# Graph attention block on one core: the segment maximum by scans on VectorE, one-hots compared on VectorE, one key product per tile, and a new order of the stages

## Chip, cores, metric

One core of one Trainium2 chip. The metric is the device time of one execution of the program in microseconds (us); times of single instructions are in ns. TensorE is called PE in the rows, VectorE DVE, ScalarE ACT, GpSimd POOL, the queue of SyncE SPq.

## What is computed

6250 nodes with 256 features; 206250 edges, sorted by destination (every node has one to itself). Graph attention, a linear-attention layer with its feed-forward part, and a mixture of eight experts follow each other. The change is in the graph attention:

```python
q = jnp.tanh(x @ Wq + bq)                       # 25 columns
k = x @ Wk + bk
w = jnp.sum(q[s] * k[d], axis=1) / d_k          # a score for each edge s -> d
wmax = jax.ops.segment_max(w, d, num_segments=N)
ew = jnp.exp(w - wmax[d])
denom = jax.ops.segment_sum(ew, d, num_segments=N)
alpha = ew / denom[d]
out = jax.ops.segment_sum(alpha[:, None] * x[s], d, num_segments=N)
```

Here x is the layer norm of the input. Behind it come `x + gnn(xn) + mix(xn)`, a layer norm, and `x + moe(...)` with the top two of eight experts; mix holds two layer norms of its own.

## The kernel before

The 6250 nodes are 49 blocks of 128 (NB). The edges of a block lie in a window of 36 tiles of 128 edges (CH), handled as six groups of six tiles (GT, NG) for keys and masks, and as nine of four (PT, NP) for the aggregation. Blocks with more edges than that, or edges that are not sorted, would go through a loop of further chunks, which does nothing with this input.

A setup normalizes the nodes, stores a table of rows (features, a one, q) and the keys in three bf16 parts. Then 49 steps run. Step s does three things side by side: the aggregation of block s (stages w0 to w8 on ScalarE, exp of mask plus bias; a0 to a8 on TensorE, four products each; mg, the merge on VectorE), the dense layers of block s-1 (q, att, o, x1T, f1a, f1b, f2a, f2b, xmT, lg, rt, h0 to h3, y0, y1), with the last experts of block s-2 (y2, y3 on TensorE, s2, s3 on VectorE), and the front of block s+1: its scores and maxima.

The front of a block before the change: SyncE spreads the destinations of 36 tiles over the 128 partitions (`spread_dst`, six transfers). ScalarE makes one-hots of them, nodes on partitions, by `Abs` and `Relu` (stages e0 to e5, L662 and L664). TensorE picks each edge's key by three products of 25 columns per tile (k0 to k5, L824). VectorE multiplies with the gathered q rows and reduces (L1200, L1203), and adds the score to a mask of 128 x 128 for each tile, keeping the maximum (L1212). The masks are made one tile at a time (L1186), most of them woven between dependent operations of a layer norm (`link_rest`) and of the router (`link_mask`). Behind the last group VectorE reduces (mx, L1222), TensorE transposes (mt, L830), VectorE takes the maximum and splits it in two bf16 parts, TensorE spreads it to the edges by 36 products of 2 columns (me, L835), and VectorE forms the bias of the exp.

GpSimd gathers the q and feature rows, 36 indirect transfers a block, a step ahead.

Every engine works through its own list of instructions in order. The order is written by hand: the string `ORDER` names the stages of a step, and each engine issues, of these stages, its own parts in that order. `AHEAD` and `FIRST` do it for the front of block 0 and for step 0, among the steps (+) of a first pass for the attention's keys and values. The stage f2b is, on TensorE, the second half of the second feed-forward product (L944), and on VectorE `norm_2_3`, two layer norms one behind the other (L1369 to L1375), whose result xm TensorE transposes in stage xmT (L892). `p_q` (stage q, L906) waits until s0, the addition of the first experts of the block ahead, is done; y2 waits for s1.

## Time and profile before

| | us |
|---|---|
| median of 3 runs | 2632.53 (2624.95 to 2636.48) |
| profiled execution, its own time | 2632.1 |
| span in the profile, first to last instruction | 2630.3 |
| TensorE busy | 2459.8 (94%) |
| TensorE weight loads busy | 2142.3 (81%) |
| VectorE busy | 2099.4 (80%) |
| ScalarE busy | 1703.8 (65%) |
| GpSimd busy | 1712.3 (65%) |
| granted clock of TensorE, mean | 0.99 of 2.4 GHz |

The span leaves 1.8 us of the execution's own time outside. An f32 product shows as two records in the rows; records of one line that follow each other are merged (x8 is four products). Ends of products are modelled, so that durations overlap the next start a little; the work is read from start to start.

### The profile page before, as it was taken

Reading aid. Unit: us, or ns where it says so; the run is one execution under the profiler, and the core shown is the slowest. Engines: PE = TensorE matmul, PEld = TensorE weight load, DVE = VectorE, ACT = ScalarE, POOL = GpSimd, SP = SyncE. Lnnn points to the kernel's source line nnn. Section 1 sums busy time; section 2 is a strip of 40 time slices with the busy share of each in tenths; the row PEclk is TensorE's granted clock in tenths of the full one; section 3 lists DMA queues with packets and bytes.
Section 4 is the critical chain, followed back from the end, with each engine's and each line's share of the span. In section 5 each row is a group of like instructions: output and inputs, shape, how many; then the busy total and the mean of one; then the engine's idle time right before and its main releaser. Section 6 shows DMA issues by size and latency. Waiting matters only on the chain.

```text
span 2630.3 us, 57829 instructions
## 1 busy us (share of the span) xinstructions
PE 2459.8 (94%) x19800; PEld 2142.3 (81%) x19801; DVE 2099.4 (80%) x8541; ACT 1703.8 (65%) x4394; POOL 1712.3 (65%) x1781
## 2 busy tenths in 40 slices
PE   6789999999999999999999999999999999999997
PEld 6455888888888888888888888888888888888886
DVE  6445888888888887888888888888887888888864
ACT  5354766766767666667667667676676676676753
POOL 1473677777776776777777767767766777777600
PEclk9989999999999999999999999999999999999998
DMA  8873455555455555555554554554554555555600
GB/s 259 266 257 110 138 141 151 152 143 167 140 142 162 142 146 152 141 148 159 143 163 140 142 162 139 142 161 141 145 159 137 145 161 143 156 146 141 162 12 5
DMA packets 213259, 391.92 MB, mean 149 GB/s; under 512 B 60569, under 2 KB 154913, under 8 KB 212449
## 3 DMA queue, kind: packets, MB, share of 16 engines
q0 software_dynamic: 84848, 257.04, 35.7%
q1 hardware_dynamic: 120144, 116.30, 14.2%
q10 hardware_dynamic: 7968, 14.83, 1.9%
q8 instruction: 159, 2.61, 0.4%
q14 instruction: 140, 1.14, 0.1%
HBM read 366.66 MB, written 21.35 MB: 148 GB/s over the span
## 4 chain that ended last, share of the span: by engine, by line
PE 35%; ACT 26%; DVE 23%; DMA 9%; SPq 4%; issue 3%; DVEq 0%; ACTq 0%
ACT weights L676 10%; DMA onehot_t<-dst_row 8%; PE bank_d L964 7%; PE bank_d L937 7%; PE bank_d L944 7%; ACT onehot_t L662 5%; ACT onehot_t L664 4%; PE bank_d L871 3%; DVE ln_small L1288 3%; DVE max_partial L1212 3%; PE bank_d L812 2%; ACT L720 2%; PE bank_agg L850 2%; ACT h_ff L720 2%; DVE ln_small L1289 2%
## 5 line engine op out<-in xcount | busy, mean ns | idle before, releaser
L572 POOL DMA_INDIRECT gathered_rows<-node_table,src_idx x1764 | 1704.5, 966 | 723.6 <-issue 551.0
L850 PE MATMUL bank_agg<-gathered_rows,weights 128*128 128x257 f32 x3528 | 808.5, 384 | 2.1 <-ACT weights L676 2.1
L850 PEld LDWEIGHTS bank_agg<-gathered_rows,weights 128*128 128x128 f32 x3528 | 670.9, 191 | 97.1 <-issue 2.4
L676 ACT ACTIVATE weights<-far_mask,exp_bias 128x128 f32<-128x128 bf16 x1764 | 544.4, 387 | 146.0 <-PE bank_agg L850 146.0
L1212 DVE SCALAR_TENSOR_TENSOR max_partial<-far_mask,scores,max_partial 128x128 f32<-128x128 bf16 x1470 | 409.7, 347 | 8.4
L964 PE MATMUL bank_d<-xn_t,w_expert 128*128 128x128 f32 x3136 | 384.1, 278 | 4.4 <-ACT h_ff L720 0.3
L1186 DVE TENSOR_SCALAR far_mask<-iota_b,dst_local 128x128 bf16<-128x128 bf16 x1764 | 381.8, 270 | 5.4 <-DVE dst_local L1173 0.2
L964 PEld LDWEIGHTS bank_d<-xn_t,w_expert 128*128 128x128 f32 x3136 | 363.0, 193 | 15.4 <-ACT h_ff L720 9.1
L662 ACT ACTIVATE onehot_t<-onehot_t,node_id 128x768 bf16<-128x768 int16 x294 | 272.8, 928 | 91.6 <-DMA onehot_t<-dst_row 91.6
L664 ACT ACTIVATE onehot_t<-onehot_t 128x768 bf16<-128x768 bf16 x294 | 247.9, 843 | 9.3
L824 PEld LDWEIGHTS bank_scores<-block_keys,onehot_t 128*128 128x128 bf16 x5292 | 173.4, 96 | 64.1 <-issue 54.7
L937 PE MATMUL bank_d<-xn_t,w_ff 128*128 128x128 f32 x1568 | 201.6, 282 | 25.3 <-ACT xn_t L691 25.3
L824 PE MATMUL bank_scores<-block_keys,onehot_t 128*128 128x25 bf16 x5292 | 177.6, 174 | 38.4 <-ACT onehot_t L664 38.1
L720 ACT ACTIVATE h_ff<-bank_d,col_vectors 128x128 f32<-128x128 f32 x588 | 162.4, 377 | 78.0 <-PE bank_d L964 77.4
L937 PEld LDWEIGHTS bank_d<-xn_t,w_ff 128*128 128x128 f32 x1568 | 184.3, 193 | 30.6 <-ACT xn_t L691 30.6
L871 PE MATMUL bank_d<-w_expert,h_ff 128*128 128x256 f32 x784 | 185.3, 379 | 0.0
L944 PE MATMUL bank_d<-w_ff,h_ff 128*128 128x256 f32 x784 | 181.1, 384 | 0.0
L691 ACT ACTIVATE xn_t<-bank_d 128x256 f32<-128x256 f32 x147 | 54.2, 369 | 166.0 <-PE bank_d L892 166.0
L944 PEld LDWEIGHTS bank_d<-w_ff,h_ff 128*128 128x128 f32 x784 | 145.0, 190 | 17.7
L871 PEld LDWEIGHTS bank_d<-w_expert,h_ff 128*128 128x128 f32 x784 | 141.5, 190 | 15.2
L706 ACT ACTIVATE h_ff<-bank_d,col_vectors 128x128 f32<-128x128 f32 x392 | 110.9, 365 | 33.1 <-PE bank_d L937 33.1
L1288 DVE TENSOR_SCALAR ln_small<-ln_small 128x1 f32<-128x1 f32 x441 | 120.1, 272 | 11.0
(200 smaller groups left out, 3085.7 us busy)
## 6 DMA issues: line engine op xcount, KB each, us to landing
onehot_t<-dst_row SPq DMA_DIRECT2D x294, 192.0 KB, 4.2
gathered_rows<-node_table,src_idx POOLq DMA_INDIRECT x1764, 2.9
own_rows<-node_table SPq DMA_DIRECT2D x49, 128.5 KB
block_x<-xn_turned SPq DMA_DIRECT2D x49, 128.0 KB
xn_t_loaded<-xn_turned SPq DMA_DIRECT2D x49, 128.0 KB
block_x<-in_xpad SPq DMA_DIRECT2D x49, 128.0 KB, 2.7
block_x<-node_table SPq DMA_DIRECT2D x49, 128.0 KB, 3.2
out<-result SPq DMA_DIRECT2D x49, 128.0 KB, 4.7
```

What stands on the lines that cost most here:

```text
L572: nc.gpsimd.indirect_dma_start(out=rows[:, par, j, :], out_offset=None, in_=table, in_offset=bass.IndirectOffsetOnAxis(ap=src_i[:, place, ...
L662: nc.scalar.activation(gap, group, ACT.Abs, bias=node_id[:, s:s + 1] if node is None else node).then_inc(G["gap"][0], 1)
L664: nc.scalar.activation(gap, gap, ACT.Relu, bias=1.0, scale=-1.0).then_inc(G["oh"][0], 1)
L676: ins = nc.scalar.activation(wgt[:, j % (RING * PT), :], farm[:, par, j, :], ACT.Exp, bias=ebias[:, par, j:j + 1])
L824: ins = pe.matmul(b_s[:, j * SM:(j + 1) * SM], onehot[:, g * GT + j, :], kcur[:, par, a * SM:(a + 1) * SM], start=(a == 0), stop=(a == 2))
L850: ins = pe.matmul(b_a[:, 0:AGG], wgt[:, j % (RING * PT), :], rows[:, par, j, 0:AGG], start=(j == 0), stop=(j == CH - 1))
L871: ins = pe.matmul(b_y[p][:, e * D:(e + 1) * D], hex_[p][:, e, m, :], s_e2[:, 2 * p + e, m, :], start=(m == 0), stop=(m == 1))
L937: ins = pe.matmul(b_d[1 + half][:, m % 4 * P:(m % 4 + 1) * P], s_w1[:, c, m * P:(m + 1) * P], xt[:, c, :], start=(c == 0), stop=(c == 1))
L944: ins = pe.matmul(b_d[0][:, 0:D], hff[:, m, :], s_w2[:, m, :], start=(m == 0), stop=(m == FC - 1))
L964: ins = pe.matmul(b_d[1 + p % 2][:, (2 * e + m) * P:(2 * e + m + 1) * P], s_e1[:, 2 * p + e, c, m * P:(m + 1) * P], xt[:, c, :], start=(c ...
L1186: return v.tensor_scalar(farm[:, par, j, :], iota_b[:, :], dloc[:, j:j + 1], -BIG, ALU.not_equal, ALU.mult)
L1212: ins = v.scalar_tensor_tensor(mx[:, k, :], farm[:, par, j, :], score[:, j:j + 1], mx[:, k, :], ALU.add, ALU.max)
```

## The change

The program keeps its stages; the front is made anew.

- **One-hots**: ScalarE's two passes go. VectorE compares the spread destinations of six tiles with the partition's node number in one operation (`compare`, stages e0 to e5). The one-hots have two buffers, and the destinations are fetched two blocks ahead in one transfer.
- **Keys**: the three parts and three more columns (the node's own score in three parts) stand side by side, and one product of 78 columns per tile gives them (`keys`), in two PSUM banks by turns. VectorE multiplies 450 elements a group with the q rows and reduces 75 at a time (`group_scores`); a small reduction gives the own score.
- **Masks**: one buffer in place of two, made six tiles at a time in one two-input compare (`mask`, stages f0 to f5); ScalarE's exp scales them by -BIG.
- **Maximum**: the maxima per tile go. The scores of all 36 tiles are transposed once (g1), scanned forwards and backwards within rows with a break between segments, the ends are scanned over the rows (g2), carried back (g3, two scans more), and transposed back (g4), where the bias is formed. The spread of the shift (36 products) goes.
- **Merge**: the own score's share is worked out of the aggregate, which has a 258th column (stages mg and mh); accumulator and own rows have one buffer in place of two.
- **Order**: `ORDER`, `AHEAD` and `FIRST` are new, and nothing is woven into the layer norm and the router any more.
- The setup also looks whether destinations descend anywhere (two passes over 1664 elements on VectorE, one product).

```diff
-ORDER = """xt t0 q qphi w0 y2 w1 e0 s2 att y3 w2 s3 a0 attT nb t1 k0 e1 w3 a1 o w4 t2 a2 w5 e2 a3 w6 a4 c x1T w7 t3
-           e3 k1 f1a k2 f1b k3 f2a t4 f2b e4 a5 w8 a6 a7 a8 t5 e5 mg k4 xmT lg h0 rt h1 k5 h2 y0 cT mx h3 mt cb2 s0
-           y1 s1 me""".split()
...
+ORDER = """q qphi w0 y2 w1 s2 att y3 w2 s3 br e0 a0 attT e1 w3 a1 k0 o w4 a2 e2 w5 a3 k1 w6 a4 x1T w7 a5 f1a e3 k2 f1b w8 f2a
+           e4 k3 f2b a6 f0 a7 f1 k4 a8 e5 mg k5 xmT f2 lg mh h0 g1 rt f3 h1 h2 g2 f4 y0 cT h3 g3 f5 cb2 s0 y1 g4 s1""".split()
...
+        farm = sb("far_mask", [P, CH, P], BF16)
+        onehot = sb("onehot_t", [P, 2, CH, P], BF16)
...
+                sp.dma_start(spread[par], dst_row[0:1, bass.ds(edge, CH * P)].broadcast_to([P, CH * P])).then_inc(
+                    G["dst"][place], 16)
...
-            def onehots(s, G, g, node=None):
...
-                nc.scalar.activation(gap, group, ACT.Abs, bias=node_id[:, s:s + 1] if node is None else node).then_inc(G["gap"][0], 1)
-                act.wait_ge(G["gap"][0], at(G["gap"], s, g + 1))
-                nc.scalar.activation(gap, gap, ACT.Relu, bias=1.0, scale=-1.0).then_inc(G["oh"][0], 1)
...
-                    ins = nc.scalar.activation(wgt[:, j % (RING * PT), :], farm[:, par, j, :], ACT.Exp,
-                                               bias=ebias[:, par, j:j + 1])
+                    ins = nc.scalar.activation(wgt[:, j % (RING * PT), :], farm[:, j, :], ACT.Exp,
+                                               bias=ebias[:, par, j:j + 1], scale=-BIG)
...
+                    pe.wait_ge(G["ku"][0], at(G["ku"], s, g - 1))
                 for j in range(GT):
-
-                    for a in range(3):
-                        ins = pe.matmul(b_s[:, j * SM:(j + 1) * SM], onehot[:, g * GT + j, :],
-                                        kcur[:, par, a * SM:(a + 1) * SM], start=(a == 0), stop=(a == 2))
+                    ins = pe.matmul(b_s[g % 2][:, j * KEYS:(j + 1) * KEYS], onehot[:, par, g * GT + j, :], kcur[:, par, :],
+                                    start=True, stop=True)
                 ins.then_inc(G["ke"][0], 1)
...
+            def turn_scores(s):
+                pe.wait_ge(M["sc"][0], at(M["sc"], s))
+                pe.transpose(t_scores, score[:, :], identf[:, :]).then_inc(M["t1"][0], 1)
+
+            def turn_ends(s):
+                pe.wait_ge(M["f0"][0], at(M["f0"], s))
+                pe.transpose(t_ends[0], fwd[:, P - 1:P], identf[0:CH, 0:CH])
+                pe.transpose(t_ends[1], bwd[:, 0:1], identf[0:CH, 0:CH]).then_inc(M["t2"][0], 1)
...
+            link(v.tensor_tensor(descends, dn[:, 0:NT], dn[:, 1:NT + 1], ALU.is_gt))
+            v.tensor_reduce(cols[:, 8:9], descends, AX.X, ALU.max).then_inc(s_desc, 1)
...
+            def mask(g, G, replaced=None):
+                tiles = slice(g * GT, (g + 1) * GT)
+                if replaced is not None:
+
+                    dve.wait_ge(M["w"][0], at(M["w"], replaced, (g * GT + GT - 1) // PT + 1))
+                v.tensor_tensor(farm[:, tiles, :], iota_b[:, :].unsqueeze(1).broadcast_to([P, GT, P]),
+                                dloc[:, tiles].unsqueeze(2).broadcast_to([P, GT, P]), ALU.not_equal).then_inc(G["far"][0], 1)
+
+            def compare(s, par, place, h, node, G, g):
+                dve.wait_ge(G["dst"][place], h * 16 + 16)
+                if G is V:
+                    fence(dve)
...
+                v.tensor_scalar(onehot[:, par, g * GT:(g + 1) * GT, :].rearrange("p a b -> p (a b)"),
+                                spread[par][:, g * GT * P:(g + 1) * GT * P], node, None, ALU.is_equal).then_inc(G["oh"][0], 1)
+
...
+            def group_scores(s, par, place, h, G, g, link):
+                dve.wait_ge(G["ke"][0], at(G["ke"], s, g + 1))
+                dve.wait_ge(G["gat"][place][g], h * G["landed"] + G["landed"])
+                tiles = slice(g * GT, (g + 1) * GT)
+                found = b_s[g % 2][:, 0:GT * KEYS].rearrange("p (t k) -> p t k", t=GT)
+                if G is M:
+                    v.tensor_reduce(start[:, tiles], found[:, :, 3 * SM:KEYS], AX.X, ALU.add)
+                v.tensor_tensor(prod, found[:, :, 0:3 * SM].rearrange("p t (a k) -> p t a k", a=3),
+                                rows[:, par, tiles, CQ:CQ + SM].unsqueeze(2).broadcast_to([P, GT, 3, SM]),
+                                ALU.mult).then_inc(G["ku"][0], 1)
+                dve.wait_ge(G["ku"][0], at(G["ku"], s, g + 1))
+                ins = v.tensor_reduce(score[:, tiles], pflat[:, :].rearrange("p (t k) -> p t k", t=GT), AX.X, ALU.add)
+                if G is M and g == NG - 1:
...
+                tick, wait, link, close = chain_of(dve, M["chain"], s)
+
+                def tile_scans():
+                    dve.wait_ge(M["t1"][0], at(M["t1"], s))
+                    link(v.tensor_tensor_scan(fwd[:, :], brk[:, 0:P], t_scores, -BIG, ALU.add, ALU.max))
+                    v.tensor_tensor_scan(bwd[:, ::-1], brk[:, 1:P + 1][:, ::-1], fwd[:, ::-1], -BIG, ALU.add,
...
+                                         ALU.max).then_inc(M["rs"][0], 1)
+
+                def carried_scans():
+                    dve.wait_ge(M["t3"][0], at(M["t3"], s))
+                    link(v.tensor_copy(cin[:, :], t_carry))
+                    link(v.tensor_tensor_scan(fwd[:, :], brk[:, 0:P], t_scores, cin[:, 0:1], ALU.add, ALU.max))
+                    v.tensor_tensor_scan(bwd[:, ::-1], brk[:, 1:P + 1][:, ::-1], fwd[:, ::-1], cin[:, 1:2], ALU.add,
...
-                    link_rest(v.tensor_tensor(y1, b_d[1][:, 0:D], y1, ALU.add))
-                    _, r = layer_norm(tick, wait, link_rest, y1, 0, x1, rv[:, R_G1:R_G1 + D])
+                    link(v.tensor_tensor(y1, b_d[1][:, 0:D], y1, ALU.add))
+                    _, r = layer_norm(tick, wait, link, y1, 0, x1, rv[:, R_G1:R_G1 + D])
```

**TensorE, from the second feed-forward product to the experts' first** (bank_scores<-block_keys is a key group, bank_agg the aggregation, L892 and L936 the transposes of xm, L954 and L998 the router). Before:

```order
L944 MATMUL bank_d<-w_ff,h_ff 128x256 x8
L850 MATMUL bank_agg<-gathered_rows,weights 128x257 x16
L824 MATMUL bank_scores<-block_keys,onehot_t 128x25 x18
L892 MATMUL bank_d<-ident_f,block_rows 128x128 x2
L954 MATMUL bank_d<-w_router,xn_t 128x8 x2
L964 MATMUL bank_d<-xn_t,w_expert 128x128 x16
L824 MATMUL bank_scores<-block_keys,onehot_t 128x25 x18
```

And after the change:

```order
L848 MATMUL bank_scores<-block_keys,onehot_t 128x78 x6
L988 MATMUL bank_d<-w_ff,h_ff 128x256 x4
L894 MATMUL bank_agg<-gathered_rows,weights 128x258 x8
L848 MATMUL bank_scores<-block_keys,onehot_t 128x78 x6
L894 MATMUL bank_agg<-gathered_rows,weights 128x258 x4
L848 MATMUL bank_scores<-block_keys,onehot_t 128x78 x6
L936 MATMUL bank_d<-ident_f,block_rows 128x128 x2
L998 MATMUL bank_d<-w_router,xn_t 128x8 x2
L1008 MATMUL bank_d<-xn_t,w_expert 128x128 x8
```

Of four aggregation groups behind the product three are left, and two key groups stand among and behind them, the last right ahead of the transposes; one key group has come between the halves of the product. The last key group stood behind 16 expert products before.

**VectorE, from the end of norm_2_3 on** (L1373 and L1467 write xm). Before:

```order
L1373 TENSOR_SCALAR block_rows<-block_rows,ln_small 128x256 [waits d_dve_chain]
L1375 TENSOR_TENSOR block_rows<-block_rows 128x256 [waits d_xm_ready]
L1253 SCALAR_TENSOR_TENSOR aggregate<-own_rows,softmax_cols,bank_agg 128x257 [waits m_old_scale_ready,m_weights_used,m_own_loaded0]
L1200 TENSOR_TENSOR score_products<-bank_scores,gathered_rows 128x150 [waits m_rows_gathered1_4,m_keys_spread]
L1203 TENSOR_REDUCE scores<-score_products 128x6 [waits m_keys_used]
L1212 SCALAR_TENSOR_TENSOR max_partial<-far_mask,scores,max_partial 128x128 [waits m_dve_chain]
L1212 SCALAR_TENSOR_TENSOR max_partial<-far_mask,scores,max_partial 128x128 x5
L1379 TENSOR_REDUCE router_small<-bank_d 128x1 [waits d_logits_ready]
```

And after:

```order
L1467 TENSOR_SCALAR block_rows<-block_rows,ln_small 128x256 [waits d_dve_chain]
L1469 TENSOR_TENSOR block_rows<-block_rows 128x256 [waits d_xm_ready]
L1242 TENSOR_TENSOR far_mask<-iota_b,dst_local 128x768 [waits m_weights_ready] x2
L1258 TENSOR_REDUCE start_scores<-bank_scores 128x6 [waits m_rows_gathered1_4,m_keys_spread]
L1259 TENSOR_TENSOR score_products<-bank_scores,gathered_rows 128x450
L1263 TENSOR_REDUCE scores<-score_products 128x6 [waits m_keys_used]
L1249 TENSOR_SCALAR onehot_t<-onehot_t,node_id 128x768 [waits m_dst_spread1,m_dve_chain]
L1313 TENSOR_SCALAR softmax_cols<-bank_agg 128x1 [waits m_weights_used]
L1314 RECIPROCAL softmax_cols<-softmax_cols 128x1 [waits m_self_gap_chain]
L1316 TENSOR_TENSOR softmax_cols<-bank_agg,softmax_cols 128x1 [waits m_self_gap_chain]
L1258 TENSOR_REDUCE start_scores<-bank_scores 128x6 [waits m_rows_gathered1_5,m_keys_spread]
```

Behind the layer norms stand two masks, a key group and then the one-hot of group 5 (L1249), for which the last key group on TensorE waits.

**VectorE, from the router's last operation to the addition of the first experts** (L1281 to L1289 are scans of the rows and of the tiles, L1405 is s0). Before:

```order
L1395 TENSOR_TENSOR router<-router 128x8 [waits d_dve_chain]
L1186 TENSOR_SCALAR far_mask<-iota_b,dst_local 128x128 x3
L1200 TENSOR_TENSOR score_products<-bank_scores,gathered_rows 128x150 [waits m_rows_gathered1_5,m_keys_spread,d_combine_ready]
L1203 TENSOR_REDUCE scores<-score_products 128x6 [waits m_keys_used]
L1212 SCALAR_TENSOR_TENSOR max_partial<-far_mask,scores,max_partial 128x128 [waits m_dve_chain]
L1212 SCALAR_TENSOR_TENSOR max_partial<-far_mask,scores,max_partial 128x128 x5
L1222 TENSOR_REDUCE max_rows<-max_partial 128x128 [waits m_dve_chain]
L1226 TENSOR_REDUCE softmax_cols<-bank_max 128x1 [waits m_max_transposed]
L1227 TENSOR_TENSOR softmax_cols<-softmax_cols,self_scores 128x1 [waits m_dve_chain]
```

And after:

```order
L1489 TENSOR_TENSOR router<-router 128x8 [waits d_dve_chain]
L1242 TENSOR_TENSOR far_mask<-iota_b,dst_local 128x768 [waits m_weights_ready,d_combine_ready]
L1281 SCALAR_TENSOR_TENSOR carry_rows<-tile_of_one_segment,bank_max 1x36 [waits m_tile_ends_turned]
L1282 SCALAR_TENSOR_TENSOR carry_rows<-tile_of_one_segment,bank_max 1x36
L1242 TENSOR_TENSOR far_mask<-iota_b,dst_local 128x768 [waits m_weights_ready]
L1287 COPY carry_cols<-bank_max 36x2 [waits m_carries_turned]
L1288 SCALAR_TENSOR_TENSOR forward_max<-segment_breaks,carry_cols,bank_max 36x128 [waits m_dve_chain]
L1289 SCALAR_TENSOR_TENSOR backward_max<-segment_breaks,carry_cols,forward_max 36x128 [waits m_dve_chain]
L1242 TENSOR_TENSOR far_mask<-iota_b,dst_local 128x768 [waits m_weights_ready]
L1500 TENSOR_TENSOR block_rows<-bank_d,block_rows 128x256 [waits d_combine_b2_ready]
L1405 SCALAR_TENSOR_TENSOR block_rows<-bank_d,router,block_rows 128x256 [waits d_expert_y_ready,d_dve_chain]
L1405 SCALAR_TENSOR_TENSOR block_rows<-bank_d,router,block_rows 128x256 [waits d_dve_chain]
```

The last key group, the maxima and their reduction have left this place; masks and scans stand there.

## Rows read from the trace of the kernel before

**Rows 1.** Busy time of each engine in a stretch, then clock, DMA share, GB/s.
```profile
300.00:2550.00 2250.00, 2157.22 (x18135) 1913.90 (x18134) 1889.39 (x7782) 1526.83 (x3967) 1580.55 (x1636) 1.00 0.52 146
```
**Rows 2.** The products of line 906 (stage q): ns min/median/max, first and last start.
```profile
L906 PE MATMUL bank_d<-xn_t_loaded,w_mix_q x392: 273/275/552, 261.5 to 2577.1; 128*128 128x128 f32 x196
```
**Rows 3.** TensorE in order of time: start, us, line, tiles, xcount, idle before.
```profile
1204.96 7.10 PE L850 MATMUL bank_agg<-gathered_rows,weights 128*128 128x257 f32 x32
1211.89 0.60 PE L824 MATMUL bank_scores<-block_keys,onehot_t 128*128 128x25 bf16 x18
1212.35 0.42 PE L892 MATMUL bank_d<-ident_f,block_rows 128*128 128x128 f32 x2
...
1226.22 1.04 PE L835 MATMUL bank_max<-shift_parts,onehot_t 128*128 128x2 bf16 x36
1227.12 1.14 PE L906 MATMUL bank_d<-xn_t_loaded,w_mix_q 128*128 128x128 f32 x8
...
1234.93 0.60 PE L824 MATMUL bank_scores<-block_keys,onehot_t 128*128 128x25 bf16 x18 [0.47 <-ACT onehot_t L664]
...
1244.62 2.05 PE L937 MATMUL bank_d<-xn_t,w_ff 128*128 128x128 f32 x16 [0.54 <-ACT xn_t L691]
...
1252.82 7.10 PE L850 MATMUL bank_agg<-gathered_rows,weights 128*128 128x257 f32 x32
```
**Rows 4.** VectorE in order of time, the same step, columns as in rows 3.
```profile
1205.16 0.42 DVE L1369 TENSOR_TENSOR block_rows<-bank_d,block_rows 128x256 f32<-128x256 f32 x1 [1.19 <-PE bank_d L944]
...
1212.33 0.48 DVE L1253 SCALAR_TENSOR_TENSOR aggregate<-own_rows,softmax_cols,bank_agg 128x257 f32<-128x257 f32 x1
...
1215.58 0.16 DVE L1384 RECIPROCAL router_small<-router_small 128x1 f32<-128x1 f32 x1 [0.43 <-ACT router L712]
...
1218.71 0.58 DVE L1186 TENSOR_SCALAR far_mask<-iota_b,dst_local 128x128 bf16<-128x128 bf16 x3
...
1225.30 0.41 DVE L1407 TENSOR_TENSOR block_rows<-bank_d,block_rows 128x256 f32<-128x256 f32 x1
...
1226.78 1.00 DVE L1298 SCALAR_TENSOR_TENSOR block_rows<-bank_agg,router,block_rows 128x256 f32<-128x256 f32 x2
...
1233.66 2.10 DVE L1186 TENSOR_SCALAR far_mask<-iota_b,dst_local 128x128 bf16<-128x128 bf16 x12
```
**Rows 5.** VectorE's instructions by form, 1000 to 1500 us: busy us, mean ns | idle.
```profile
L1186 DVE TENSOR_SCALAR far_mask<-iota_b,dst_local 128x128 bf16<-128x128 bf16 x360 | 77.8, 265 | 1.1
...
L1200 DVE TENSOR_TENSOR score_products<-bank_scores,gathered_rows 128x150 f32<-128x150 f32 x63 | 19.6, 311 | 10.8 <-PE bank_scores L824 10.8
L1203 DVE TENSOR_REDUCE scores<-score_products 128x6 f32<-128x150 f32 x63 | 19.5, 309 | 2.2
...
L1222 DVE TENSOR_REDUCE max_rows<-max_partial 128x128 f32<-128x768 f32 x10 | 14.9, 1488 | 0.3
...
L1356 DVE TENSOR_TENSOR block_rows<-bank_d,block_rows 128x256 f32<-128x256 f32 x10 | 4.2, 425 | 7.8 <-PE bank_d L926 7.8
...
L1385 DVE TENSOR_SCALAR router<-router,router_small 128x8 f32<-128x8 f32 x10 | 2.3, 226 | 0.0
```
**Rows 6.** ScalarE's one-hot passes, page of the profile, costliest groups: busy, mean ns | idle.
```profile
L662 ACT ACTIVATE onehot_t<-onehot_t,node_id 128x768 bf16<-128x768 int16 x294 | 272.8, 928 | 91.6 <-DMA onehot_t<-dst_row 91.6
```
**Rows 7.** TensorE in order of time, last blocks, columns as in rows 3.
```profile
2564.70 5.60 PE L964 MATMUL bank_d<-xn_t,w_expert 128*128 128x128 f32 x48
...
2606.75 0.69 PE L892 MATMUL bank_d<-ident_f,block_rows 128*128 128x128 f32 x2 [6.88 <-DVE block_rows L1373]
...
2608.78 7.10 PE L964 MATMUL bank_d<-xn_t,w_expert 128*128 128x128 f32 x48
```
**Rows 8.** TensorE in order of time, first pass for keys and values.
```profile
144.91 3.78 PE L812 MATMUL bank_d<-block_rows,block_x 128*128 128x512 f32 x4 [2.99 <-DMA block_x<-xn_turned]
```
**Rows 9.** Busy time of each engine behind that gap, columns as in rows 1.
```profile
145.00:150.00 5.00, 5.00 (x26) 2.66 (x26) 1.21 (x4) 0.79 (x3) 3.78 (x5) 0.50 1.00 399
```
**Rows 10.** VectorE's pass over 1664 elements in the setup, by form.
```profile
L1051 DVE TENSOR_REDUCE gathered_rows<-onehot_t 128x13 f32<-128x1664 int32 x1 | 1.9, 1887 | 4.2 <-DMA onehot_t<-in_dst_n 4.2
```

518 lines of the change are left out of this document (263 added, 255 removed).

## Prediction

> **What bounds the kernel now.** I read, in this order, the busy times of the long middle, the instructions of TensorE and of VectorE in one step in order of time, the groups of instructions by form for prices, and last the stretches where TensorE is not covered. From 300 to 2550 us TensorE is busy 2157 of 2250 us and VectorE 1889 [rows 1]. A step (one block of 128 nodes) is 48.24 us: the first product of each of 49 blocks starts from 261.5 to 2577.1 us, 48 steps apart [rows 2]. The step that I walk through runs from 1204.96 to 1252.82, 47.86 us [rows 3]. TensorE works through it nearly without a gap, so it is the bound. Its gaps are small: 0.47 us ahead of a key product whose one-hot ScalarE had not ready and 0.54 us ahead of the feed-forward product for its transposed input [rows 3]. VectorE is nearly as full, and what counts is where in a step TensorE waits for it.
>
> I cut the step at three starts of TensorE: **A**, from the q product (1227.12) to the end of the second feed-forward product (1252.82), 25.70 us; **B**, from there to the transposes of xm (1204.96 to 1212.35), 7.39 us; **C**, from there to the next q product (1212.35 to 1227.12), 14.77 us. In B VectorE does two layer norms (norm_2_3), from 1205.16 to 1212.33, 7.17 us [rows 4], and TensorE covers them with four aggregation groups, 32 records in 6.93 us, and one key group, 0.46 us [rows 3]. The cover is exact to 0.1 us. That is the place to watch.
>
> **The change, part by part.** *TensorE's work.* 108 key products of 25 columns become 36 of 78. Six groups of 0.46 us (1211.89 to 1212.35) cost 2.76 us a step. A group of six wide products I price at 0.27 us: the old 18 products give 25 ns each, whatever they do; bounds 0.15 us (six at the old pace) and 0.46 us (no gain), 0.27 being 78 columns at the pace of the aggregation's 257 in 217 ns for four passes, with a margin. That saves 1.1 us. The 36 products that spread the shift go, 0.90 us (1226.22 to 1227.12), and one transpose of 0.2 us; six small transposes in four places come, 0.6 us by the row of L892 (0.24 us a pair, 1212.35). Net -1.6 us of work a step. The 258th column is below 0.1 us.
>
> *ScalarE* loses 294 Abs of 928 ns (843 ns for each Relu behind it), some 10 us a step [rows 6]; I count it at nothing but the 0.47 us wait on TensorE, for ScalarE is busy 1527 of 2250 us [rows 1] and none of its other results comes late. SyncE sends one spread where there were six, two blocks ahead, and one load of own rows behind the merge of the block ahead; both land a stage or more before they are read. GpSimd's gathers stay as they are.
>
> *VectorE*, prices by form [rows 5]. Gone: 36 masks (12 in 2.10 us, so 0.175 each [rows 4], 6.3 us), the 36 maxima, the reduction of 1.49 us, the chain to the shift. New: six *masks of six tiles* (768 elements, a two-input compare). The two-input rows of 150 and 256 elements take 311 and 425 ns, so 1.08 ns an element: 0.97 us, some 0.87 from start to start, as each mask row of 265 ns takes 175. If two elements went at a time, 0.56. I take 0.87, since no two-input row goes faster. Six *one-hot compares* (768, one input, 16 bit): the mask row takes 265 ns for 128, the 8-element row with a scalar column 226, so 0.33 ns an element: 0.47 us; at 1.08 ns it would be 0.96. I take 0.47, as the operation is the same as the mask's. *Key groups*: the product and the reduction of 150 elements (311 and 309 ns) become 450, 0.62 each, and a small reduction comes ahead: 1.41 us a group with its waits. *Scans* on 36 x 128: by the two-input rows 0.29 us; by the slowest row per element, the reduction of 768 in 1.49, 0.38, and 0.42 with a scalar column. I take the upper end, for in a scan each element needs the one ahead of it. In sum VectorE's work falls by 2 to 3 of some 40 us a step, but masks no longer fill the gaps of the layer norm and the router.
>
> The Trainium skill, *Vector Engine (DVE) Microarchitecture Reference*, section "Performance modes", says that a two-input operation of 2-byte operands ran at one element a cycle where one element is read 16 times in a row. That speaks against this change's masks, which could else go two at a time; a step would be 1.2 us shorter without it. The Trainium skill, *DVE: opcode table, instruction layouts, handler registers and perf-mode slots*, section "Datapath and trigger behaviour", has the built-in scan at half throughput; with the two-input row in its place C would be 0.3 us shorter. No row here shows a scan or such a mask.
>
> *Order, the largest term.* Of the one-hots, e5 now stands on VectorE behind norm_2_3, the masks f0 and f1 and the key group k4; on TensorE k5, which waits for e5, stands ahead of the transposes of xm, and one aggregation group has gone from B to A.
>
> **Stretch A**: 25.70, +1.73 for one aggregation group more (8 records of 217 ns), -0.76 for four cheaper key groups, -0.6 and -0.7 for the two waits with their latency (one-hots come early; a5 stands under the evacuation of x1), and +0.5, since y2 needs the bank that s1 frees, and three operations of g4 stand ahead of s1. That is 25.9. The other meetings have cover: norm_1, no longer woven with masks, has a2, a3, k1 and a4 on TensorE beside it, 5.5 us for some 4; if one of these were gone, x1T would wait too.
>
> **Stretch B**: 0.20 to VectorE's start and 7.17 for norm_2_3 (the same two rows), f0 and f1 1.74, k4 1.41, e5 0.47, k5 on TensorE 0.3: 11.3 us. TensorE has three groups and k4, 5.5 us, to cover 11.0: it stands for some 5.5 us in every step. So B is +3.9.
>
> **Stretch C**: TensorE's work is 1.3 us less. But VectorE's queue from e5 to s0, for which q waits, is: self gap 0.55 (three like the reciprocal's 0.16 and waits), k5 1.41, f2 0.87, logits 0.16, merge 0.4, g1 0.9 (two scans), router 2.75 (3.13 with nine masks woven in, 1215.58 to 1218.71), f3 0.87, g2 0.45, f4 0.87, g3 1.1, f5 0.87, cb2 and s0 1.48 (1225.30 to 1226.78) [rows 4], in sum 12.6, and it must wait some 0.5 us for the transposed scores and 2 us for the carries, which stand behind h3 on TensorE. C comes to 15.0, +0.2.
>
> Sum: 25.9 + 11.3 + 15.0 = 52.2, **+4.3 us a step**.
>
> *The clock.* In the last block the same two layer norms stand uncovered: TensorE idles 6.88 us, and then the 48 records of the expert product take 7.10 us where 5.60 was the rule, and the transposes ahead of them 0.69 in place of 0.42 [rows 3, 7]: at least 1.8 us lost. An idle stretch of 2.99 us ahead of 144.91 was followed by granted clock 0.50, the 1.2 GHz level, too [rows 8, 9]. A stall of 5.5 us lies between the two. The bounds are 0 and 2.5 us a step; I take 1.3, as part of the loss falls into waits that are there anyway and not every stall need do it.
>
> 47 steps (1 to 47; the last has no front, and step 0 its own order) at +5.6 give +263. *Setup*: two more passes of VectorE over 1664 elements, 1.89 us each by L1051 [rows 10], ahead of the statistics: +3.7; the one-hots of two blocks in place of one are fetched while the DMA engines are at 0.9 and more: 1.18 MB at the 399 GB/s seen there [rows 9], +3. The forecast is 2632.1 (the profiled execution: span 2630.3 and 1.8 around it) + 263 + 7 = **2902 us**. The median of the runs, 2632.5, is the same within 0.4.
>
> **Rivals.** (1) *TensorE's work decides, faster.* If VectorE's queue were ahead at every meeting, a step would lose the 1.6 us of work and the waits of 1.3 us: 2632 - 47 x 2.9 = 2496. For it: TensorE is the bound now. Against it: the stretch from the feed-forward product to e5 would have to be below 5.5 us, and norm_2_3 alone takes 7.2. It decides only from there. Chance 0.04. (2) *The layer norm alone shows*: masks, k4 and e5 cost next to nothing behind it. B is then 7.7, and the step 25.9 + 7.7 + 14.0 = 47.6 or about nothing, 2625 to 2640; they would have to take 0.3 in place of 3.6 us. 0.04. (3) *The stall without the clock's fall*: +4.3 a step, 2841. 0.20. (4) *VectorE is the bound all through*: compares and scans at their high ends, so that A too waits for it; e5 is 0.5 later, and six compares add 2.9 us to a queue that has some 8 us of waits in this walk: a step of some 55 with the clock's loss, 2940 to 2990. For it: no row shows a compare of 768. Against it: e0 to e4 fall where VectorE waits. 0.15. The forecast as priced has 0.57.
>
> **Numbers.** The range takes in (3), (4) and the bounds of the mask (0.4 each for f0, f1, f5, -1.2 a step, -56) and of the clock (+56): 2785 to 2985. About 0.5% is what a measurement of this kernel can tell: faster 0.05 (rival 1 and a little of rival 2), same 0.03, slower 0.92.
>
> **What would show it.** TensorE idles 4 to 6 us ahead of the last key group of each step, released by VectorE's one-hot compare; the granted clock dips in each step; compares near 0.47, masks near 0.95, products and reductions near 0.62, scans 0.3 to 0.45 us; the key products 0.27 us a group. I am wrong if TensorE does not stand there, if the step is below 48.2 us, or if the time comes from the setup.

## The result, and the profile after

| | before | after |
|---|---|---|
| median, us | 2634.29 (4 runs, 2624.95 to 2636.48) | 2939.83 (4 runs, 2939.03 to 2943.66) |
| ratio | 1 | 1.117 (95%: 1.1141 to 1.12) |
| span of the profile, us | 2630.3 | 2937.4 |
| mean step, us | 48.24 | 54.48 |

The changed kernel is 11.7% slower; forecast was 2902, so 38 us of the loss were missed. The first view is the products of stage q (their line is L950 now), then one long stretch (columns as in [rows 1]).

```profile
L950 PE MATMUL bank_d<-xn_t_loaded,w_mix_q x392: 272/275/423, 269.8 to 2885.0; 128*128 128x128 f32 x196
```
```profile
300.00:2860.00 2560.00, 2216.58 (x13432) 1941.98 (x13432) 1849.86 (x5652) 1100.88 (x3428) 1621.35 (x1641) 0.91 0.47 128
```

First starts from 269.8 to 2885.0 are 48 steps of 54.48 us, against [rows 2]. So +6.24 us x 48 = 299.5, +8.3 ahead of the first q (261.5 before) and 0.8 less behind the last, in sum the 307.1 by which the spans differ. TensorE, busy 0.96 of the stretch in [rows 1], is busy 0.87 now, at a mean clock of 0.91. It idles more, and it is slower where it works.

TensorE in one step, in order of time (start, us, line, tiles, xcount, idle before):

```profile
1253.84 1.16 PE L950 MATMUL bank_d<-xn_t_loaded,w_mix_q 128*128 128x128 f32 x8 [0.84 <-DVE block_rows L1405]
```
```profile
1279.42 3.64 PE L894 MATMUL bank_agg<-gathered_rows,weights 128*128 128x258 f32 x16
1282.90 0.37 PE L848 MATMUL bank_scores<-block_keys,onehot_t 128*128 128x78 bf16 x6
1283.11 1.98 PE L894 MATMUL bank_agg<-gathered_rows,weights 128*128 128x258 f32 x8
1290.56 0.57 PE L848 MATMUL bank_scores<-block_keys,onehot_t 128*128 128x78 bf16 x6 [5.47 <-DVE onehot_t L1249]
1290.92 0.67 PE L936 MATMUL bank_d<-ident_f,block_rows 128*128 128x128 f32 x2
1292.07 1.02 PE L998 MATMUL bank_d<-w_router,xn_t 128*128 128x8 f32 x4 [0.47 <-ACT xn_t L717]
1292.94 3.76 PE L1008 MATMUL bank_d<-xn_t,w_expert 128*128 128x128 f32 x16
...
1302.88 1.95 PE L1008 MATMUL bank_d<-xn_t,w_expert 128*128 128x128 f32 x16
...
1308.44 1.16 PE L950 MATMUL bank_d<-xn_t_loaded,w_mix_q 128*128 128x128 f32 x8 [0.84 <-DVE block_rows L1405]
```

Cut as in the prediction: A, from q (1253.84) to the end of the second feed-forward product (1279.42), is 25.58 us; B, to the transposes of xm (1290.92), 11.50; C, to the next q (1308.44), 17.52; in sum 54.60. Against [rows 3] A is -0.12, B +4.11, C +2.75. The fourth row of the second fence is the wait: group 5's key product stands 5.47 us, released by VectorE's compare.

VectorE over the same pause, in order of time, same columns:

```profile
1279.69 0.42 DVE L1463 TENSOR_TENSOR block_rows<-bank_d,block_rows 128x256 f32<-128x256 f32 x1 [0.51 <-PE bank_d L988]
...
1286.60 0.42 DVE L1469 TENSOR_TENSOR block_rows<-block_rows 128x256 f32<-128x256 f32 x1
1286.95 1.82 DVE L1242 TENSOR_TENSOR far_mask<-iota_b,dst_local 128x768 bf16<-128x768 bf16 x2
1288.68 0.17 DVE L1258 TENSOR_REDUCE start_scores<-bank_scores 128x6 f32<-128x18 f32 x1
1288.77 0.62 DVE L1259 TENSOR_TENSOR score_products<-bank_scores,gathered_rows 128x450 f32<-128x450 f32 x1
1289.42 0.62 DVE L1263 TENSOR_REDUCE scores<-score_products 128x6 f32<-128x450 f32 x1
1290.08 0.42 DVE L1249 TENSOR_SCALAR onehot_t<-onehot_t,node_id 128x768 bf16<-128x768 int16 x1
```

It never rests there: the two layer norms (1279.69 to 1286.95), masks f0 and f1, the read of k4, and only then e5, on which TensorE waits. The clock in the same stretch (busy times of the engines, then granted clock, DMA share, GB/s):

```profile
1283.00:1285.00 2.00, 2.00 (x15) 1.52 (x12) 1.79 (x7) 0.00 (x0) 1.69 (x2) 1.00 0.45 109
...
1288.00:1290.00 2.00, 0.00 (x0) 0.00 (x0) 1.97 (x4) 0.00 (x0) 1.54 (x2) 0.50 0.28 73
1290.00:1297.00 7.00, 5.97 (x31) 5.52 (x32) 3.56 (x12) 2.49 (x6) 5.48 (x6) 0.50 0.45 120
...
1298.00:1308.00 10.00, 9.60 (x66) 8.06 (x64) 7.13 (x23) 5.17 (x15) 7.71 (x8) 1.00 0.40 111
```

The pause itself begins at full clock; from inside it until 1297 the granted clock is 0.50, the 1.2 GHz level. TensorE's work behind the pause takes longer, nearly double where it is dense: the 16 records of h0 (1292.94) take 3.76 us, 16 records of the same form at 1302.88 take 1.95.

VectorE's new instructions by form, 1000 to 1500 us (busy us, mean ns | idle before):

```profile
L1242 DVE TENSOR_TENSOR far_mask<-iota_b,dst_local 128x768 bf16<-128x768 bf16 x54 | 50.1, 942 | 0.3
L1263 DVE TENSOR_REDUCE scores<-score_products 128x6 f32<-128x450 f32 x56 | 34.8, 622 | 1.9
L1259 DVE TENSOR_TENSOR score_products<-bank_scores,gathered_rows 128x450 f32<-128x450 f32 x56 | 34.5, 616 | 0.0
L1249 DVE TENSOR_SCALAR onehot_t<-onehot_t,node_id 128x768 bf16<-128x768 int16 x55 | 22.8, 429 | 1.3
```

And one of the scans, all of its 49 instances (ns min/median/max, first and last start):

```profile
L1275 DVE TENSOR_TENSOR_SCAN forward_max<-segment_breaks,bank_max x49: 401/411/413, 176.3 to 2826.0; 36x128 f32<-36x128 f32 x49
```

Mask 942 ns (forecast 0.97 us), product and reduction 616 and 622 (0.62), compare 429 (0.47), scan 411 (0.42). The scans that start from a column, L1288 and L1289, take 472 and 477, above the 0.42 and outside the 0.3 to 0.45 that were to be seen.

### The profile page after: what moved, and what is told of

Read it like the earlier page. It is cut to its first block, busy times and chain, and to the rows that moved or that the text cites. A ratio compares the mean times of both kernels' runs of the same rounds, so it can differ in the third digit from the quotient of the medians.

```text
span 2937.4 us, 44706 instructions
## 1 busy us (share of the span) xinstructions
PE 2503.8 (85%) x14755; PEld 2155.5 (73%) x14756; DVE 2046.9 (70%) x6252; ACT 1243.7 (42%) x3806; POOL 1751.3 (60%) x1782
## 3 DMA queue, kind: packets, MB, share of 16 engines
q8 instruction: 119, 1.95, 0.3%
## 4 chain that ended last, share of the span: by engine, by line
PE 69%; DVE 25%; issue 3%; DMA 2%; ACT 1%; SPq 0%; DVEq 0%; ACTq 0%
PE bank_agg L894 18%; PE bank_d L1008 16%; PE bank_d L981 6%; PE bank_d L915 6%; PE bank_d L988 6%; DVE far_mask L1242 4%; PE bank_agg L915 3%; DVE block_rows L1405 3%; DVE ln_small L1395 3%; PE bank_d L838 3%; PE bank_scores L848 2%; DVE ln_small L1396 2%; PE bank_d L998 2%; PE bank_d L970 2%; PE bank_d L936 2%
## 5 line engine op out<-in xcount | busy, mean ns | idle before, releaser
L606 POOL DMA_INDIRECT gathered_rows<-node_table,src_idx x1764 | 1742.9, 988 | 965.6 <-issue 546.2
L894 PE MATMUL bank_agg<-gathered_rows,weights 128*128 128x258 f32 x3528 | 834.0, 384 | 2.9 <-ACT weights L701 2.9
L1008 PE MATMUL bank_d<-xn_t,w_expert 128*128 128x128 f32 x3136 | 482.2, 322 | 0.0
L1008 PEld LDWEIGHTS bank_d<-xn_t,w_expert 128*128 128x128 f32 x3136 | 467.9, 238 | 9.0
L848 PE MATMUL bank_scores<-block_keys,onehot_t 128*128 128x78 bf16 x1764 | 119.7, 209 | 264.5 <-DVE onehot_t L1249 256.7
L848 PEld LDWEIGHTS bank_scores<-block_keys,onehot_t 128*128 128x128 bf16 x1764 | 101.5, 103 | 318.1 <-DVE onehot_t L1249 275.6
L1242 DVE TENSOR_TENSOR far_mask<-iota_b,dst_local 128x768 bf16<-128x768 bf16 x294 | 273.2, 943 | 2.0 <-DVE router L1489 0.3
L708 ACT ACTIVATE softmax_cols<-softmax_cols 128x1 f32<-128x1 f32 x49 | 9.9, 203 | 611.9 <-DVE softmax_cols L1316 611.9
L1258 DVE TENSOR_REDUCE start_scores<-bank_scores 128x6 f32<-128x18 f32 x294 | 50.9, 173 | 229.3 <-PE bank_scores L848 229.3
L1263 DVE TENSOR_REDUCE scores<-score_products 128x6 f32<-128x450 f32 x294 | 182.8, 622 | 10.0
L1259 DVE TENSOR_TENSOR score_products<-bank_scores,gathered_rows 128x450 f32<-128x450 f32 x294 | 181.2, 616 | 0.0
L717 ACT ACTIVATE xn_t<-bank_d 128x256 f32<-128x256 f32 x147 | 56.3, 383 | 186.0 <-PE bank_d L936 186.0
```

Of the source, the lines that this page charges most:

```text
L606: nc.gpsimd.indirect_dma_start(out=rows[:, par, j, :], out_offset=None, in_=table, in_offset=bass.IndirectOffsetOnAxis(ap=src_i[:, place, ...
L848: ins = pe.matmul(b_s[g % 2][:, j * KEYS:(j + 1) * KEYS], onehot[:, par, g * GT + j, :], kcur[:, par, :], start=True, stop=True)
L894: ins = pe.matmul(b_a[:, 0:n], wgt[:, j % (RING * PT), :], rows[:, par, j, 0:n], start=(j == 0), stop=(j == CH - 1))
L1008: ins = pe.matmul(b_d[1 + p % 2][:, (2 * e + m) * P:(2 * e + m + 1) * P], s_e1[:, 2 * p + e, c, m * P:(m + 1) * P], xt[:, c, :], start=(c ...
L1242: v.tensor_tensor(farm[:, tiles, :], iota_b[:, :].unsqueeze(1).broadcast_to([P, GT, P]), dloc[:, tiles].unsqueeze(2).broadcast_to([P, GT, ...
L1259: v.tensor_tensor(prod, found[:, :, 0:3 * SM].rearrange("p t (a k) -> p t a k", a=3), rows[:, par, tiles, CQ:CQ + SM].unsqueeze(2).broadca ...
```

## Experiments

All times are medians, with the ratio to the kernel before on the same chip; steps are means over 48, from the first and last start of q. The kernels ran on several chips, on which the kernel before took 2616 to 2634 us. Steps can be compared across them all the same: A, which seven of the kernels (after, e5_early, masks_early, warm, e5_mg, warm22, e5_mg_lg) have in common, takes 25.59 us in 46 of the 48 steps of each. Single steps are shown below; where other steps differ, the text says so. Every kernel but warm, warm22 and narrow changes the string `ORDER` alone. Theory Q, mine: what a step loses is VectorE's queue ahead of e5, and the half clock that TensorE's pause brings. Its rivals: only the queue counts (N); VectorE is full and any order would do the same (V). A customer of VectorE's queue is an operation on another engine that waits for something in it.

| kernel | us | ratio, 95% | step, us |
|---|---|---|---|
| after | 2939.8 | 1.114 to 1.120 | 54.48 |
| e5_early | 2901.3 | 1.107 to 1.112 | 53.65 |
| masks_early | 2832.2 | 1.080 to 1.085 | 52.20 |
| warm | 2975.3 | 1.133 to 1.139 | 55.12 |
| woven | 2744.8 | 1.044 to 1.052 | 50.60 |
| e5_mg | 2810.0 | 1.069 to 1.073 | 51.72 |
| warm22 | 2820.4 | 1.073 to 1.077 | 51.98 |
| woven2 | 2582.0 | 0.983 to 0.986 | 46.92 |
| narrow | 2987.2 | 1.137 to 1.140 | 55.36 |
| e5_mg_lg | 2750.0 | 1.048 to 1.053 | 50.48 |
| woven3 | 2583.2 | 0.984 to 0.988 | 47.00 |
| woven4 | 2560.6 | 0.978 to 0.981 | 46.52 |

### e5_early: one compare moved

```diff
-e4 k3 f2b a6 f0 a7 f1 k4 a8 e5 mg k5 xmT f2 lg mh h0
+e4 e5 k3 f2b a6 f0 a7 f1 k4 a8 mg k5 xmT f2 lg mh h0
```

> Theory Q (group 5's key product waits for compare e5, which stands on VectorE behind norm_2_3, two masks and group 4's read; TensorE's pause of 5.47 us then halves its clock for some 10 us): with e5 alone moved ahead of norm_2_3, group 5's keys start as soon as group 4 is read or sooner, TensorE's longest pause at that place falls to the wait for norm_2_3 itself (about 1.5 to 2 us), B goes from 11.5 to about 7.5, the half clock mostly goes and C falls by 2 to 2.5: step 48 to 48.5 instead of 54.5, time 2610 to 2670 us. Rival N (the queue but no clock loss worth the name): B falls and C stays, step 50.4, about 2740 us. Rival V (VectorE has no room in the step whatever the order): the same wait turns up elsewhere, 2880 us or more.

2901 is in V's range, and far from those of Q and N: of a step of 54.48 only 0.83 us went, and the wait turned up elsewhere, as V said. That the order can't help is what masks_early and woven2 refute. TensorE at the place (columns as above):

```profile
1269.52 0.37 PE L848 MATMUL bank_scores<-block_keys,onehot_t 128*128 128x78 bf16 x6
1271.22 0.44 PE L936 MATMUL bank_d<-ident_f,block_rows 128*128 128x128 f32 x2 [1.32 <-DVE block_rows L1467]
1275.78 1.02 PE L998 MATMUL bank_d<-w_router,xn_t 128*128 128x8 f32 x4 [4.13 <-ACT xn_t L717]
```

Group 5's keys no longer wait, and the layer norm's own wait is 1.32 us, near the 1.5 to 2 of Q. But the logits then wait 4.13 us, and 1.32 + 4.13 is the old 5.47. ScalarE, one step earlier, shows why:

```profile
1221.57 0.20 ACT L708 ACTIVATE softmax_cols<-softmax_cols 128x1 f32<-128x1 f32 x1 [12.50 <-DVE softmax_cols L1316]
1221.67 0.37 ACT L717 ACTIVATE xn_t<-bank_d 128x256 f32<-128x256 f32 x1
```

ScalarE's copy of xm transposed (L717) stands behind the self weight of mg (L708), and that waits for VectorE's self gap (L1316), behind f0, f1 and k4 on VectorE. One queue had two customers. The row of a wait names only the releaser that came last; taking it away uncovers the other. The half clock stays too (h0 still 3.76, in every fourth step 3.4).

### masks_early: the queue made shorter

```diff
-w7 a5 f1a e3 k2 f1b w8 f2a e4 k3 f2b a6 f0 a7 f1 k4 a8 e5
+w7 a5 f1a e3 f0 k2 f1b w8 f2a e4 f1 k3 f2b a6 a7 k4 a8 e5
```

> Only masks f0 and f1 are moved ahead (f0 behind e3, f1 behind e4), e5 stays. Theory Q: the queue ahead of e5 loses 2 x 0.87 = 1.74 us, the pause goes from 5.47 to about 3.7 us, and if the clock falls a little later and for less long, step 52 to 52.8: 2815 to 2860 us. If the clock falls by the same amount: 52.8, 2855 us. Rival V (no room on VectorE ahead of norm_2_3): the masks push k3 and norm_2_3 later by as much as they give back, 2920 to 2950 us.

2832, in the range of Q. The pause went from 5.47 to 3.70, by the 1.77 us that two masks take (0.87 each was priced), so f0 and f1 found room in A (25.59 us as before) and V falls. The step fell 2.28. The other 0.5 is in C, whose work is the same: 17.01 us in the mean where it was 17.48, with a granted clock of 0.85 in place of 0.81. This shorter cut gained more than e5_early, since it is ahead of both customers.

### warm and warm22: the clock by itself

No wait is taken away; products without a reader fill the pause, in all steps but the first two.

```diff
             def keys(s, par, G, g, warm=0):
+                for i in range(warm):
+                    pe.matmul(b_e[:, 0:P], s_e1[:, 0, 0, 0:P], s_e1[:, 0, 1, 0:P], start=True, stop=True)
                 pe.wait_ge(G["oh"][0], at(G["oh"], s, g + 1))
...
```

> The kernel after with 40 products of 128 columns without a reader ahead of group 5's key product, in the pause (40 x 0.12 = 4.8 us of the 5.47), in every step but the first two. No wait goes. Theory Q says the clock loss behind the pause is worth 2 to 2.5 us a step: windows of 1 us behind the pause read 1.00, C goes from 17.5 to about 15, time 2815 to 2845 us. If the clock's loss is the 1.3 us of the forecast: about 2875 us. Rival N (clock not on the path): 2930 to 2945 us, or longer if the products overrun the pause.

2975, outside every range, though N had allowed for an overrun. I had priced a product as one record, and it is two passes, two records of 0.113 us: 40 products took 9.09 us and overran the pause by more than they gave. Yet C, from xmT to q, was 15.06 where it had been 17.52, so N fails here too. With 22:

> The kernel warm with 22 products in place of 40: in the trace of warm each of them took 0.227 us in two passes, so the 40 took 9.09 us and overran the pause of 5.47 by 3.6; 22 take 5.0 us and fit. Theory Q, by warm's own stretch from xmT to q (15.06 us against 17.52): the clock stays at 1.00, B stays 11.3 to 11.5, C is 15.1, step 52.0: 2805 to 2830 us. If warm's clock was kept by the longer run of products and not by filling the pause: C 16 to 17.5, 2860 to 2940 us.

2820, as Q said. TensorE, and then the stretch behind the pause:

```profile
1241.99 5.07 PE L845 MATMUL bank_extra<-w_expert 128*128 128x128 f32 x44
1247.62 0.39 PE L851 MATMUL bank_scores<-block_keys,onehot_t 128*128 128x78 bf16 x6 [0.56 <-DVE onehot_t L1252]
1247.84 0.41 PE L939 MATMUL bank_d<-ident_f,block_rows 128*128 128x128 f32 x2
1248.73 0.61 PE L1001 MATMUL bank_d<-w_router,xn_t 128*128 128x8 f32 x4 [0.47 <-ACT xn_t L718]
1249.20 2.03 PE L1011 MATMUL bank_d<-xn_t,w_expert 128*128 128x128 f32 x16
...
1262.89 1.16 PE L953 MATMUL bank_d<-xn_t_loaded,w_mix_q 128*128 128x128 f32 x8 [0.84 <-DVE block_rows L1408]
```
```profile
1249.00:1255.00 6.00, 5.87 (x52) 5.67 (x52) 4.99 (x20) 3.88 (x11) 4.63 (x5) 1.00 0.40 110
```

VectorE's compare comes when it came before; only TensorE was kept at work. The clock is 1.00, h0 takes 2.03 in place of 3.76, C (1247.84 to 1262.89) is 15.05 in place of 17.52, the mean step 51.98 in place of 54.48. **The half clock costs 2.5 us a step** here, 120 us of the kernel's time (111 by the two ratios to the kernel before). That is 40% of the 6.24; rival N falls.

### woven: first try at an order without the pause

```diff
-a0 attT e1 w3
+a0 e1 attT w3
...
-w7 a5 f1a e3 k2 f1b w8 f2a e4 k3 f2b a6 f0 a7 f1 k4 a8 e5 mg k5 xmT f2
+w7 f1a e3 f0 k2 f1b w8 e4 f1 f2a k3 e5 f2 f2b a5 a6 a7 a8 k4 mg xmT k5
...
-g3 f5 cb2 s0 y1 g4 s1
+g3 cb2 s0 y1 s1 g4 f5
```

> Order alone: e5, f0, f1 and f2 stand in VectorE's idle stretches of the feed-forward part, aggregation group a5 goes back behind f2b as cover for norm_2_3, g4 goes behind s1, f5 last. Theory Q: no pause of over 2 us is left, B 7 to 7.5, C 14.5 to 15, A 25 to 25.7 (a5's 0.7 us leaves it): step 46.5 to 48, 2540 to 2625 us, at or under the time of the kernel before. Rival V (VectorE's 39.5 us of work with its chains sets the step): masks in A delay norm_1's or relu's chain, step 50 or more, 2720 us or more.

2745: above Q's range, and in V's. But the place was again mg ahead of xmT: the logits waited 2.18 us for ScalarE's copy, and h0 ran at half clock (3.35 us here, 3.76 in most steps). V's condition was that masks delay the work in A; A took 24.3 us, so they did not, and this range of V was reached without V. I should have read ScalarE's queue before I moved VectorE's.

### e5_mg and e5_mg_lg: customer after customer

```diff
-e4 e5 k3 f2b a6 f0 a7 f1 k4 a8 mg k5 xmT f2 lg mh h0
+e4 e5 k3 f2b a6 f0 a7 f1 k4 a8 k5 xmT mg f2 lg mh h0
```

> The kernel after with e5 ahead of norm_2_3 and, beyond e5_early, the mark mg (VectorE's self gap and ScalarE's self weight) behind xmT in place of ahead of k5 and xmT. Theory Q2 (in e5_early the pause of 5.47 us became 1.34 + 4.13 us, since ScalarE's self weight, queued ahead of its copy of xmT, waits for mg on VectorE behind f0, f1 and k4): the 4.13 us go to about 0.5, the logits come 1.0 us behind xmT, B with that wait 8 us; a pause of 1 to 1.5 us is left ahead of g1's turn, since k4 and k5 stand behind two masks. Step 50 to 50.7: 2715 to 2760 us. Rival C (the copy of xmT waits for something else): the 4 us stay, 2890 us or more. Rival V (VectorE full): the 4 us move to g1 and the router whole, 2850 us or more.

The 4.13 us went to 0.47, which settles mg, but 2810 is 50 us more than Q2 had. A third wait had come up, 2.16 us ahead of h2, for ScalarE's gelu of h0; and the pauses of 1.31 and 0.47 us still brought the half clock (h0 3.58 us in this step). ScalarE's side:

```profile
1243.43 0.20 ACT L708 ACTIVATE softmax_cols<-softmax_cols 128x1 f32<-128x1 f32 x1 [4.44 <-DVE softmax_cols L1316]
1244.37 0.27 ACT L738 ACTIVATE router<-bank_d,router_small 128x8 f32<-128x8 f32 x1 [0.74 <-DVE router_small L1473]
...
1244.74 1.28 ACT L746 ACT_TABLE_LOAD   x1
1246.04 2.17 ACT L746 ACTIVATE h_ff<-bank_d,col_vectors 128x128 f32<-128x128 f32 x8
```

The gelu stands behind the logits' exp, and that behind VectorE's maximum of the logits (L1473), queued behind two masks, two reads, mg and f2.

The clock is another matter here. The two pauses are the same in every step, yet h0 takes 3.3 us or more in 26 of the first 47 steps and 2.03 in 21. C is 18.75 us in both kinds, since the steps at full clock wait ahead of g1 instead, for the scores of group 5:

```profile
1138.35 0.29 PE L864 MATMUL bank_max<-ident_f,scores 128*36 128x128 f32 x1 [1.46 <-DVE scores L1263]
```

So half clock ahead of a wait cost nothing. In eight steps of the second kind, this one among them, the clock fell behind the wait ahead of h2 instead (granted 0.50 from 1144 to 1146), and C was 20.3: there it cost 1.6 us.

```diff
-f1 k4 a8 k5 xmT mg f2 lg mh h0
+f1 k4 a8 xmT lg k5 mg f2 mh h0
```

> The kernel e5_mg with group 5's keys and their read (k5) moved behind the logits, so that on VectorE the logits' maximum stands ahead of k5, mg and mask f2. Theory Q3 (the 2.16 us that TensorE waits in e5_mg ahead of h2 for ScalarE's h_ff go back to the same VectorE queue: ScalarE's exponential of the logits, and behind it the table load of 1.28 us and the gelu of h0, wait for VectorE's maximum, which stands behind two masks, two groups' reads, mg and f2): the maximum comes 2.4 us earlier, the 2.16 us go: step 51.7 to 49.5, 2695 to 2725 us. Rival T (ScalarE's table load and gelu themselves are what h2 waits for): 2795 to 2815 us.

2750, between the two: the wait ahead of h2 is 1.07 in place of 2.16, and C is 17.74 in nearly all steps. The wait ahead of g1, 1.34 us, is not new: e5_mg has it too in its steps at full clock, and here too it stands only in some. Half of what Q3 named was the maximum; the other half was something else, and I looked for it in woven3.

### woven2, woven3, woven4: the queue spread over the step

woven2 against after:

```diff
-w7 a5 f1a e3 k2 f1b w8 f2a e4 k3 f2b a6 f0 a7 f1 k4 a8 e5 mg k5 xmT f2 lg mh h0 g1 rt
+w7 f1a e3 f0 k2 f1b w8 e4 f2a e5 k3 f1 f2b a5 a6 a7 a8 k4 k5 xmT lg mg mh h0 g1 f2 rt
...
-g3 f5 cb2 s0 y1 g4 s1
+g3 cb2 s0 y1 s1 g4 f5
```

> Order alone: e5, f0 and f1 in VectorE's idle stretches ahead of norm_2_3, f2 behind g1, a5 back behind f2b as cover, mg behind xmT and the logits, g4 behind s1, f5 last. Theory Q2: norm_2_3 starts 0.5 us behind f2b, B 7.5 to 8, the logits 1 us behind xmT, no pause of over 1.5 us, the granted clock at 0.99 or more, A 24.5 to 25.3, C 14.5 to 15.3: step 47 to 48, 2565 to 2615 us, about the kernel before or under it. Rival V (VectorE's work sets the step once the waits are gone): step 49.5 to 50.5 as in woven, 2690 us or more.

2582: in the range of Q2, and under the kernel before by 1.6%. The granted clock is 0.99, and VectorE, 0.84 busy (1839 of 2200 us), did not hold it; V is out as the reason for the kernel after.

woven3 against woven2:

```diff
-w7 f1a e3 f0 k2 f1b w8 e4 f2a e5 k3 f1 f2b a5 a6 a7 a8 k4 k5 xmT lg mg mh h0
+w7 k2 f1a e3 f0 f1b w8 e4 f2a e5 k3 f1 f2b a5 a6 a7 a8 k4 xmT lg k5 mg mh h0
```

> The kernel woven2 with two changes of order: k5 behind the logits as in e5_mg_lg, and k2 behind x1T (group 2's keys cover a part of the 0.47 us wait for ScalarE's copy). Theory Q3: the 1.04 us ahead of h2 go and 0.2 us ahead of the feed-forward: step 46.9 to 45.7, 2515 to 2545 us, 3% under the kernel before, against its 48.2 us a step. Rival V (by now VectorE, busy 0.84 of the time in woven2, holds the step): 2570 to 2590 us, with the waits at g2 or g3 instead.

2583, no gain: V's number, though not V's waits, for none came up at g2 or g3. k2, moved up, waited 0.47 us for its own compare. And most of the wait ahead of h2 stayed, 0.85 us in most steps (1.07 in this one) where woven2 had 1.04. ScalarE:

```profile
1252.04 0.19 ACT L738 ACTIVATION_READ_ACCUMULATOR router<-bank_d,router_small 128x1 f32 x1
1253.64 0.20 ACT L708 ACTIVATE softmax_cols<-softmax_cols 128x1 f32<-128x1 f32 x1 [1.40 <-DVE softmax_cols L1316]
1253.86 1.28 ACT L746 ACT_TABLE_LOAD   x1
1255.15 2.17 ACT L746 ACTIVATE h_ff<-bank_d,col_vectors 128x128 f32<-128x128 f32 x8
```

mg again: its self weight now stands between the exp and the table load, and waits 1.40 us. So woven4, against woven2:

```diff
-a7 a8 k4 k5 xmT lg mg mh h0
+a7 a8 xmT mg k4 lg k5 mh h0
```

> The kernel woven2 with mg directly behind xmT and k4, the logits and k5 behind it (order xmT mg k4 lg k5); k2 stands where woven2 has it. Theory Q4 (the 1.07 us ahead of h2 in woven3 are ScalarE's self weight, which stands ahead of the table load and waits 1.40 us for VectorE's mg behind k5): mg now costs VectorE 0.46 us ahead of k4 and ScalarE nothing, the table load ends 2 us earlier, the wait ahead of h2 goes: step 46.9 to 45.9, 2525 to 2545 us. Rival V (VectorE, busy 0.84, holds the step): 2570 to 2590 us, the microsecond turning up at g1, g2 or y0.

2561, 2.1% under the kernel before, short of the 2525 to 2545. The wait ahead of h2 is gone, as Q4 said, and part of it came back ahead of xmT and g1. One step of TensorE:

```profile
1226.38 0.44 PE L936 MATMUL bank_d<-ident_f,block_rows 128*128 128x128 f32 x2 [0.39 <-DVE block_rows L1467]
...
1227.29 0.61 PE L998 MATMUL bank_d<-w_router,xn_t 128*128 128x8 f32 x4 [0.26 <-ACT xn_t L717]
...
1230.55 0.29 PE L864 MATMUL bank_max<-ident_f,scores 128*36 128x128 f32 x1 [0.56 <-DVE scores L1263]
...
1241.13 1.16 PE L950 MATMUL bank_d<-xn_t_loaded,w_mix_q 128*128 128x128 f32 x8
...
1265.44 7.12 PE L894 MATMUL bank_agg<-gathered_rows,weights 128*128 128x258 f32 x32
1272.96 0.44 PE L936 MATMUL bank_d<-ident_f,block_rows 128*128 128x128 f32 x2 [0.39 <-DVE block_rows L1467]
```

A is 24.31, B 7.52, C 14.75, where [rows 3] had 25.70, 7.39, 14.77. The change's new operations are cheap enough; all the slowdown was in their order.

Up to the 19th step nearly all steps take 46.10 us, behind it 46.5 or more (once 52.55). From there on VectorE's read of group 5 waits for gathered rows, which it never does before. Rows from 1150 to 2400 us, GpSimd's gathers and VectorE's first operation on a key group (busy us, mean ns | idle before, by releaser):

```profile
L606 POOL DMA_INDIRECT gathered_rows<-node_table,src_idx x965 | 956.3, 991 | 294.0 <-issue 293.7 <-PE bank_agg L894 0.3
L1258 DVE TENSOR_REDUCE start_scores<-bank_scores 128x6 f32<-128x18 f32 x162 | 28.2, 174 | 74.4 <-PE bank_scores L848 61.7 <-DMA gathered_rows<-node_table,src_idx 12.7
```

965 gathers in 1250 us are 1.295 us each, so 36 of a block take 46.6 us, and GpSimd hardly waits for another engine. The order has brought the step down to the time of the gathers; in the step of 52.55 us VectorE waited 3.31 for them. This, too, keeps woven4 from the range of Q4; while the gathers keep this pace, no order of the stages can hold a step much below 46.6.

### narrow: the wide key product undone

```diff
-                    ins = pe.matmul(b_s[g % 2][:, j * KEYS:(j + 1) * KEYS], onehot[:, par, g * GT + j, :], kcur[:, par, :],
-                                    start=True, stop=True)
+                    for c in range(3):
+                        ins = pe.matmul(b_s[g % 2][:, j * KEYS + 26 * c:j * KEYS + 26 * c + 26], onehot[:, par, g * GT + j, :],
+                                        kcur[:, par, 26 * c:26 * c + 26], start=True, stop=True)
```

> The kernel after with each tile's one keys' product of 78 columns put out as three of 26 columns, to the same bank, output the same: 18 products a group for 6. Theory Q (the products' count, not their columns, is what a group costs; group of 18 in the kernel before 0.46 us, group of 6 now 0.21): +0.25 us x 6 groups, nearly all on TensorE's path since it is busy in A: +1.2 to 1.5 us a step, 2995 to 3015 us. Rival (the wide product saved nothing that the path feels): within 15 us of the kernel after, 2925 to 2955 us.

2987, +0.88 us a step, under the 1.2 forecast. A group of 18 takes 0.45 us from start to start, one of six 0.21 (1282.90 to 1283.11 above). The rows of narrow:

```profile
1245.51 0.60 PE L849 MATMUL bank_scores<-block_keys,onehot_t 128*128 128x26 bf16 x18
...
1253.07 0.65 PE L849 MATMUL bank_scores<-block_keys,onehot_t 128*128 128x26 bf16 x18 [5.12 <-DVE onehot_t L1250]
```

Four groups lie in A, 4 x 0.24 = 0.96. The fifth (k4) is work ahead of the pause, which shrank from 5.47 to 5.12, so it costs nothing; that I had forgotten. The sixth (k5), behind the pause, adds 0.13 (0.49 to the transposes, where it was 0.36). C came out 0.17 shorter in the mean; its time changes from step to step with the clock (16.7 to 18.2). The rival, no cost, falls.

## Why the prediction was right or wrong

- **The bound and the place.** Right. The uncovered stretch was B, and TensorE stood there for 5.47 us (forecast 5.5), released by e5; B 11.50 (11.3), A 25.58 (25.9). masks_early shows the queue's price, two masks 1.77 us (1.74).
- **Rivals 1 and 2** needed the stretch to e5 in 5.5 us or masks at next to nothing. They fell with the first rows. But the order, not the work, kept the kernel from them: woven4 comes near what rival 1 hoped, at 46.5 us a step where it had 45, and GpSimd's gathers, which rival 1 did not count, take 46.6.
- **The clock, the term that was mis-sized.** I took 1.3 us a step, from bounds of 0 and 2.5, since "part of the loss falls into waits that are there anyway and not every stall need do it". It measures 2.5, the upper bound: C without the clock's fall is 15.05 (warm22) and was forecast at 15.0. Neither reason held for this kernel: h0 takes 3.76 us in each of the 47 steps, and while the half clock lasts xmT, the logits, h0 and the first of h1 stand on the path, with one wait of 0.47 us between them. In e5_mg, with shorter pauses and a wait close behind h0, both do hold. Rival 3 (2841) was this miss the other way: it is warm22, at 2820.
- **Why the sum came near all the same.** The 1.2 us that the clock's term lacked are 58 us in 48 steps, more than the 38 by which the forecast was short; B adds 10 (0.2 a step), the 48th step 6, setup 2. Against that, A was 0.3 us less than forecast (15 us), and single steps were compared: the one walked through is 0.38 us below its mean [rows 2], the one after 0.12 above, 24 us too much. The 0.38 is the wait for one-hots: 0.47 in that step, 38.1 us in all from 300 to 2550, 0.8 a step, and the change takes all of it. These errors have nothing to do with each other; that they leave 38 us is in part luck.
- **Rival 4, VectorE full**, gives 2940 to 2990, and the result lies at its lower end, yet it is not the cause: its compares at the high end came out at 429 ns, below the price taken; VectorE idles in A, masks moved there cost nothing, and woven2 runs 46.92 us a step with all of VectorE's work. A right number is no proof of a mechanism.
- **Prices.** Key group 0.21 us, forecast 0.27: six at 35 ns, above the old 25 and still near the lower bound of 0.15. (The 217 ns by which it was priced are one record of the aggregation, half a product, and not a whole one.) Mask, compare, product and the scans without a column lie within 0.04 us, the scans with a column 0.06 above. The mask of 768 elements takes 942 ns, 1.2 each, the compare of as many with one input 429. By the Trainium skill, *Vector Engine (DVE) Microarchitecture Reference*, section "Performance modes", a two-input operation of 2-byte operands with one element read 16 times went one at a time. The mask reads each of its second elements 128 times in a row, and the trace agrees. The scan of 128 elements takes 411 ns, where 256 of a two-input operation took 425 [rows 5]. Half throughput is also what the Trainium skill has for the built-in scan, *DVE: opcode table, instruction layouts, handler registers and perf-mode slots*, section "Datapath and trigger behaviour"; the trace agrees.
- **Setup.** +8.3 us to the first q; forecast 6.7.
- **What I did not see** ahead of the experiments: that e5 was one of three things in VectorE's queue with a customer behind it: the others are mg's self gap, for which ScalarE's copy of xm stood in line, and the maximum of the logits, for which its gelu did. The prediction names e5 alone; with only e5 put right, 39 us of the 307 by which the spans differ came back (2898.1 against 2937.4; 21 us by the ratios).

## What to carry to other kernels

When a wait is released by an engine that was busy all through, list everything that stands behind the same queue, on every engine (a copy on ScalarE behind a small operation that waits there counts), before you move one item: taking away the last releaser only shows the next. Price a pause of TensorE as its length plus the half clock behind it, at its upper bound where the work behind it is dense and on the path, and at little where a wait for another engine follows soon. And ask whether wide operations can be placed where their engine idles; here the same work in another order took the ratio to the kernel before from 1.117 to 0.979. There it ended at another engine's own list, GpSimd's gathers, 46.6 us a block; such a list sets the floor that an order can reach.

## What was not expected of the hardware

- A pause of 5.47 us was followed by 6.5 to 7 us at the 1.2 GHz level, worth 2.5 us each time. Shorter pauses do it too, but not all and not always. Behind 3.70 us (masks_early) h0 took 3.35 to 3.76 in every step. Behind 1.31 and 0.47 close together (e5_mg) it took 3.3 or more in 26 of 47 steps and 2.03 in 21, behind 1.52 and 0.47 (e5_mg_lg) between 2.8 and 3.8 in 29 and 2.02 in 18, with pauses that differ by some 0.1 us among the steps. Behind 0.39 and 0.26 (woven4) it was 2.03 throughout. What decides between equal pauses is open.
- ScalarE's table load ahead of the gelu took 1.28 us, and the gelu began 0.01 us behind it (1253.86 and 1255.15 in woven3). The Trainium skill, *ScalarE: Activation LUTs*, section "What ACT_TABLE_LOAD costs", has 1283 ns and a drain of some 1380 ns for each switch. The trace agrees on the first figure, and shows no such time between the load and the operations around it.
